# Second layer: edge-weight bias by turned features in every phase, and four tiles by TensorE in every third step

## The diff under test

The bias of the edge weights is no longer added into the weights by a second matmul for each tile. As the bias matrix is the same for all edges, its part of the message is the source features times that matrix: TensorE turns a step's features (`turn_x`), ScalarE copies them out of PSUM (`copy_xt`), and `turn_in` becomes two accumulating matmuls, the message against the identity and the bias matrix against the turned features. In the second layer's phases 2 to 4 and in the last layer every third step (buffer 2) gathers four tiles on TensorE and four by DMA, instead of three and five. Lags in ScalarE's lists change, `turn_out` writes into another bank, and several waits are added.

```diff
 def tiles_by_pe(p, b=0):
     if plain(p):
         return 6 if b == 2 else 5
-    return 2 if p == 1 else 3
+    if p == 1:
+        return 2
+    return 4 if b == 2 else 3
...
+        ps_xt = bank(7, RW + P)[:, RW:RW + P]
+
         def ps_out(p):
-            return bank(7, RW) if p == 1 else bank(5, RW)
+            return bank(5, RW) if plain(p) else bank(7, CH)[:, 2 * RW:3 * RW]
...
-            first = (((0, 1), (2, 3), (4, 6))[b] if plain(p) else (6,))[k // 3]
+            first = (((0, 1), (2, 3), (4, 6))[b] if plain(p) else (6, 5 if p == L3 else 4))[k // 3]
...
+            def copy_xt(p):
+                def copy(s_, h, b, r):
+                    act.wait_ge(xt_ready, s_ + steps_before(p) + 1)
+                    if started(s_, 2):
+                        act.wait_ge(scan_done, s_ + (steps_before(p) - 1))
+                    if started(s_, 3):
+                        act.wait_ge(in_ready, s_ + (steps_before(p) - 2))
+                    s.copy(xt[b], ps_xt).then_inc(xt_copied, 1)
+                return copy
...
                 if p == 1:
-                    half_steps(act, [(gelu1, 0, None), (gelu2, 1, None), (store_h2, 2, None),
+                    half_steps(act, [(gelu1, 0, None), (gelu2, 1, None), (store_h2, 2, None), (copy_xt(p), 6, 0),
                                      (copy_y(p), 10, 0), (store_y(p), 11, 0)])
                 else:
-                    half_steps(act, [(hots_apart(p), 0, 0), (copy_y(p), 10, 0), (hots(p), 1, 0), (store_y(p), 11, 0)])
+                    half_steps(act, [(copy_xt(p), 8, 0), (hots_apart(p), 0, 0), (copy_y(p), 13, 0), (hots(p), 1, 0), (store_y(p), 13, 0)])
...
-            half_steps(act, [(relu3, 2, None), (hots_apart(L3), 0, 0), (copy_y(L3), 12, 0), (hots(L3), 1, 0), (store_y(L3), 13, 0)])
+            half_steps(act, [(relu3, 2, None), (hots_apart(L3), 0, 0), (copy_y(L3), 11, 0), (hots(L3), 1, 0), (store_y(L3), 12, 0)])
...
                     if started(s_, 1) or p > 1:
                         pe.wait_ge(scan_done, n)
-                        if p == 1:
+                        if not plain(p):
                             pe.wait_ge(y_copied, n)
-                    te.transpose(ps_in, sent, ident).then_inc(in_ready, 1)
+                    if p < L2:
+                        pe.wait_ge(xt_copied, n + 1)
+                        te.matmul(ps_in, sent, ident, start=True, stop=False)
+                        te.matmul(ps_in, nw[:, W_EDGE, :], xt[b], start=False, stop=True).then_inc(in_ready, 1)
+                    else:
+                        te.transpose(ps_in, sent, ident).then_inc(in_ready, 1)
+
+                def turn_x(s_, h, b, r, p=p):
+                    n = s_ + steps_before(p)
+                    pe.wait_ge(xg3_loaded[b], rows_in(p, r, b))
+                    pe.wait_ge(pick_done, n + 1)
+                    if started(s_, 1) or p > 1:
+                        pe.wait_ge(xt_copied, n)
+                    if started(s_, 3):
+                        pe.wait_ge(scan_done, n - 2)
+                        pe.wait_ge(y_copied, n - 2)
+                    te.transpose(ps_xt, xg3[:, b, :], ident).then_inc(xt_ready, 1)
 
                 def turn_out(s_, h, b, r, p=p):
...
+                    if p < L2:
+                        pe.wait_ge(xt_copied, min(s_ + 3, S) + steps_before(p) if isinstance(s_, int) else n + 3)
                     te.transpose(ps_out(p), run[b], ident).then_inc(out_ready, 1)
...
-                        te.matmul(o, hb[q][:, k * P:(k + 1) * P], kw3_sb[:, :], start=True, stop=False)
-                        last = te.matmul(o, ones_low[:, :], bias_rows[:, 0, 0:W], start=False, stop=True)
+                        last = te.matmul(o, hb[q][:, k * P:(k + 1) * P], kw3_sb[:, :], start=True, stop=True)
                     last.then_inc(w_ready, 1)
...
                 if p == 1:
                     half_steps(pe, [(first, 0, None), (second, 1, None), (weights, 2, None), (gather, 0, 0),
-                                    (turn_out, 10, 0), (turn_in, 8, 1)])
+                                    (turn_out, 10, 0), (turn_x, 4, 1), (turn_in, 8, 1)])
                 elif p < L2:
-                    half_steps(pe, [(weights, 2, None), (gather, 0, 0), (turn_out, 8, 0), (turn_in, 6, 1)])
+                    half_steps(pe, [(weights, 2, None), (gather, 0, 0), (turn_out, 8, 0), (turn_x, 2, 1), (turn_in, 6, 1)])
```

More of the change, by code:

```diff
@@ L36 @@
 L0, L1, L2, L3 = 0, 1, 1 + DEPTH, 3 + DEPTH
-W_ROOT, W_1A, W_1B, W_2A, W_2B, NWM = 0, 4, 5, 6, 7, 8
+W_ROOT, W_1A, W_1B, W_2A, W_2B, W_EDGE, NWM = 0, 4, 5, 6, 7, 8, 9
 B_ROOT, B_1A, B_1B, B_2A, B_2B, B_BIAS, B_GAMMA, B_BETA, NBR = 0, 4, 5, 6, 7, 8, 9, 10, 11
@@ L297, in gnn_resnorm @@
         hot = [take(NG * (6 if b == 2 else 5) * P // 2).bitcast(bf16) for b in range(3)]
-        apart = take(NG * 3 * P // 2).bitcast(bf16)
+        apart = take(NG * 4 * P // 2).bitcast(bf16)
         picked = take(6 * GF)
@@ L304, in gnn_resnorm @@
         xs_r = take(CH)
+        xt = [take(P) for _ in range(3)]
         yg, agg = take(NF), take(NF)
@@ L356, in gnn_resnorm @@
         msg_ready = sem("msg_ready")
+        xt_ready, xt_copied = sem("xt_ready"), sem("xt_copied")
         in_ready, scan_done, out_ready, y_copied = sem("in_ready"), sem("scan_done"), sem("out_ready"), sem("y_copied")
@@ L676, in gather @@
                             pool.wait_ge(w_free, s_ * 2 + (halves_before(p) - 2))
+                            if p < L2:
+                                pool.wait_ge(xt_ready, s_ + (steps_before(p) - 2))
                     pool.nop(nofuse=True)
@@ L791, in hots_apart @@
             def hots_apart(p):
-                m = tiles_by_pe(p)
                 def stage(s_, h, b, r):
+                    m = tiles_by_pe(p, b)
                     act.wait_ge(key_loaded[b], (turns(p, r, b) + 1) * 16)
@@ L1299, in pick @@
                                 dve.wait_ge(w_free, s_ * 2 + (halves_before(p) - 2))
+                                if p < L2:
+                                    dve.wait_ge(xt_ready, s_ + (steps_before(p) - 2))
                         v.tensor_reduce(xg3[:, b, (R - m) * F:RW].rearrange("p (k f) -> p k f", f=F), pk, X, ALU.add).then_inc(pick_done, 1)
@@ L1450, in outer_first @@
         return np.ascontiguousarray(w.reshape(w.shape[:-1] + (F, F)).swapaxes(-1, -2)).reshape(w.shape)
-    mats = list(a['L1_gnn_root_W']) + [a[f'L2_gnn_{k}'] for k in ('w1a', 'w1b', 'w2a', 'w2b')]
+    mats = list(a['L1_gnn_root_W']) + [a[f'L2_gnn_{k}'] for k in ('w1a', 'w1b', 'w2a', 'w2b')] + [a['L1_gnn_kb3'].reshape(F, F)]
     node_w = np.zeros((P, NWM, P), np.float32)
```

## The computation

```python
w = _kernel_net(edge_attr, kW1, kb1, kW2, kb2, kW3, kb3).reshape(-1, LATENT, LATENT)   # ends in h @ kW3 + kb3
...
for i in range(DEPTH):
    msg = jnp.einsum('ei,eio->eo', nodes[src], w)
    agg = jax.ops.segment_sum(msg, dst, num_segments=n)
    agg = agg * inv_deg
    nodes = jax.nn.gelu(agg + nodes @ root_W[i] + root_b[i])
...
# last layer
w = jax.nn.relu(efeat @ W1 + b1) @ W2 + b2
msg = jnp.einsum('ei,eio->eo', h[src], w.reshape(E, IN_DIM, OUT_DIM))
agg = jax.ops.segment_sum(msg, dst, num_segments=N)
```

## Where the time went without the edit

| | before |
|---|---|
| profiled execution's own time, us | 6844.13 |
| span of the profile, us | 6842.3 |
| TensorE busy | 82% |
| VectorE busy | 87% |
| ScalarE busy | 45% |
| GpSimd busy | 73% |
| bias matmuls of `weights` (L993) | 3232, busy 881.7 us |
| indirect DMAs of the phases (L679) | 3166, busy 3018.0 us |

### One profiled run, no edit

The page is one execution under the profiler, slowest core; times in us unless marked ns, Lnnn a source line. Parts: engine busy times, 40 slices in busy tenths (PEclk is TensorE's granted clock), DMA queues, the critical chain, the costliest instruction groups (busy, mean ns, idle before and its releaser), DMA issues. The chain is left out here.

```text
span 6842.3 us, 149994 instructions
## 1 busy us (share of the span) xinstructions
PE 5576.6 (82%) x42499; PEld 4018.6 (59%) x42499; DVE 5966.8 (87%) x6901; ACT 3076.0 (45%) x5200; POOL 5025.5 (73%) x4657
## 2 busy tenths in 40 slices
PE   5567776767676599997999799979997996968885
PEld 3333333334343366664888588858886896955553
DVE  6799999999999777775999799979997996959996
ACT  4455666666666433332444344435443000015553
POOL 8888777777777566665777677767776776767775
PEclk8788889898989799998999899989998998979998
DMA  4344444454545433332444344434443332322221
GB/s 127 111 140 150 156 162 157 160 159 159 160 158 161 118 99 100 99 99 74 117 117 117 85 113 117 117 84 115 117 118 83 76 78 54 78 43 52 53 52 35
DMA packets 821079, 747.15 MB, mean 109 GB/s; under 512 B 307526, under 2 KB 568513, under 8 KB 820732
## 3 DMA queue, kind: packets, MB, share of 16 engines
q1 hardware_dynamic: 447868, 346.07, 19.2%
q10 hardware_dynamic: 237552, 311.17, 13.0%
q0 software_dynamic: 135568, 88.78, 8.1%
HBM read 427.63 MB, written 317.85 MB: 109 GB/s over the span
## 5 line engine op out<-in xcount | busy, mean ns | idle before, releaser
L679 POOL DMA_INDIRECT xg<-node_table,idx x3166 | 3018.0, 953 | 1181.4 <-issue 867.1
L992 PE MATMUL psum<-kw_sb,arena 128*128 128x256 f32 x6464 | 1802.5, 381 | 0.0
L944 PE MATMUL psum<-arena 128*128 128x144 bf16 x22410 | 1531.1, 228 | 188.5 <-ACT arena L810 121.3
L944 PEld LDWEIGHTS psum<-arena 128*128 128x128 bf16 x22410 | 1448.8, 98 | 295.3 <-issue 240.4
L1320 DVE TENSOR_REDUCE arena<-arena 128x64 f32<-128x1024 f32 x1010 | 1222.1, 1210 | 204.3 <-PE psum L962 203.9
L1311 DVE TENSOR_TENSOR arena<-psum,xg 128x1024 f32<-128x1024 f32 x1010 | 1225.3, 1213 | 94.3 <-PE psum L993 57.5
L562 POOL DMA_INDIRECT xg<-in_x_rep,idx x808 | 1094.1, 1354 | 258.4 <-issue 220.0
L992 PEld LDWEIGHTS psum<-kw_sb,arena 128*128 128x128 f32 x6464 | 993.7, 192 | 384.1 <-issue 96.6
L1151 DVE TENSOR_TENSOR_SCAN arena<-arena 128x1026 f32<-128x1026 f32 x404 | 948.3, 2385 | 99.9 <-POOL arena L573 99.5
L880 PE MATMUL psum<-arena,wa_sb 128*128 128x512 f32 x808 | 577.0, 854 | 488.9 <-DVE arena L1124 486.2
L819 ACT COPY arena<-psum 128x128 f32<-128x128 f32 x707 | 185.9, 263 | 1676.5 <-PE psum L969 1639.6
(11 more groups left out here) (211 smaller groups left out, 6174.4 us busy)
## 6 DMA issues: line engine op xcount, KB each, us to landing
softmax_sums<-arena ACTq DMA_DIRECT2D x202, 1024.0 KB, 5.8
arena<-edge_hidden SPq DMA_DIRECT2D x606, 256.0 KB
arena<-start_mask SPq DMA_DIRECT2D x202, 256.0 KB, 3.8
edge_hidden<-arena ACTq DMA_DIRECT2D x202, 256.0 KB
xg<-node_table,idx POOLq DMA_INDIRECT x3166
running_sums<-arena ACTq DMA_DIRECT2D x707, 64.0 KB
arena<-src_key SPq DMA_DIRECT2D x404, 96.0 KB
arena<-ef_parts SPq DMA_DIRECT2D x1212, 21.0 KB
```

The lines of the kernel that those rows point to most:

```text
L679: pool.indirect_dma_start(xg3[:, b, k * F:(k + 1) * F], None, tables[p], bass.IndirectOffsetOnAxis(ap=idx3[:, b, k:k + 1], axis=0)).then_i ...
L944: last = te.matmul(ps_g(p, b, k), hot[b][:, (j * m + k) * P:(j * m + k + 1) * P], xs[part][:, j * GF:(j + 1) * GF], start=(j == 0 and part ...
L992: te.matmul(o, hb[q][:, k * P:(k + 1) * P], kw3_sb[:, :], start=True, stop=False)
```

## On the chip

New time over old: 1.1569, so slower.

The changed kernel takes 7914.09 us (median of 4 runs, 7901.33 to 7922.71) against 6839.73 us before: a ratio of 1.1569, 95% interval 1.1547 to 1.159. It is slower by 1074 us.

A forecast was written before the change was run, and what follows sets the result against it. The prediction took a loop through ScalarE's copy, TensorE's weights and the key loads to bound phases 2 to 4. Its sum was 6840 + 710 - 55, about 7495 us, range 7310 to 7660.

The forecast's parts named there:

- The loop: Phases 2 to 4: copy_y behind hots_apart closes a loop of 8.45 us, about 8.6 every third step; some 710 us more.
- The clock, the term that failed: Inside the loop of phases 2 to 4: turn and two matmuls about 0.7 us, four weight matmuls without bias 1.8 us.
- The last layer: Last layer (phase 7): gains some 10 us.
- Phase 1: Phase 1: no keys on ScalarE's path, TensorE busy throughout; saves about 0.45 us in 101 steps, 45 us.
- The bound without the loop: Phases 2 to 4, if copy_y never holds TensorE: VectorE's work bounds the step near 6.13 us.
- The other side: Keys reach ScalarE early enough that copy_y never holds TensorE: kernel about 6745 us; faster by over 0.2% given 0.09.

## Looking back

### Why the prediction was right in direction and too small

The main cause of the measured 1074 us is the order of ScalarE's list in phases 2 to 4, together with the new waits of TensorE. The copy of a step's turned sums was moved behind the one-hot distances of a step six later; these wait for keys that are loaded only after TensorE's weights; and TensorE now waits for the copy before it makes the next weights. With the copy alone moved ahead of the distances, all else as changed, the kernel took 6885.93 us, and phases 2 to 4 fell from 3130.8 to 2111.1 us.

- *The loop.* The prediction read it from the old trace, 8.45 us a step, or 8.6 with the larger distances of every third step, against 6.25 us. The mechanism was right. A step with three tiles in which the clock stayed up took 8.61 us, where 8.45 was forecast. With the wait filled by matmuls that nobody reads, which held the clock, eight steps in a row took 8.92 us each with four tiles in every third step, and nine steps 8.75 with three tiles throughout: the term was some 0.3 us a step too small. With three tiles most of that lies between the turn and the issue of the next keys, 3.60 to 3.90 us where the sum has about 3.4. With the clock held, phases 2 to 4 took 798 us more than before, against 710 forecast. One link is only implied in the prediction: the keys' own wait is long over, and they follow the weights because SyncE issues the load of the hidden edge features ahead of them; in 400 us SyncE's queue waited 298.4 us for the weights, all of it ahead of that load.
- *The clock, the term that failed.* The prediction priced the turn, the two matmuls and the four weight matmuls at about 0.7 and 1.8 us, their durations at full clock, though its own loop left TensorE idle for over 2 us ahead of them in every step. In eight of 12 steps in a row they took 4.15 to 4.94 us in place of that 2.5, in the other four 2.64 to 2.84. After a wait of 2.44 us the weights alone took 2.98 us in place of 1.89, and the granted clock of phase 2 was 0.87, a mix of 2.4 and 1.2 GHz, where it was 1.00 before. All of it lies inside the loop, so it counted in full. With 24 unread matmuls in the wait the clock was 0.99 and the kernel 273 us faster, 7640.67 us; 261.8 of these lie in phases 2 to 4. The Trainium skill, page "TensorE: Matmul & The Clock Gate", section "HAM oscillation — how this bites in real kernels", describes a loop whose waits throttle TensorE so that every burst starts at half clock. The trace agrees in part: the weights ran slow in eight of the 12 steps and at full clock in four, and `turn_x` itself, first after the wait, took 0.30 us in ten of the 12, as it did with the clock held.
- *The last layer.* A gain of some 10 us was forecast, without its working. It became 39 us slower, and with three tiles throughout it took 723.4 us, as before. A gather of 36 matmuls takes 2.42 us between VectorE's two products, where 27 take 1.85. VectorE's pick waited 28.7 us in 300 us for it, and GpSimd then waited 45.8 us for VectorE, against 2.0 before. The price of the larger gather between two waits was missing from this term.
- *Phase 1.* Forecast 45 us of gain, measured 42.9: TensorE bounds it, it lost eight bias matmuls a step, and no keys are on ScalarE's path there.
- *The bound without the loop.* The prediction put it at 6.13 us a step with four tiles, set by VectorE's work. With the copy moved ahead, phases 2 to 4 took 2111.1 us, 40 more than before, and with three tiles as well 2083.6. So even in a good order the fourth tile cost 27.5 us: GpSimd waited 26.0 us in 400 for VectorE's products, against 1.5 with three tiles.

The forecast that was 419 us short thus misses mainly by the clock, 261.8 us, then by the size of the loop, 88, and by the last layer, 49.

The other side, that the keys come early enough, did not happen: ScalarE waited 1659.5 us for keys in the kernel after.

The waits of TensorE that close the loop ask for a copy whose data it does not use. In the code the messages, the turned features and the turned sums now share a PSUM bank. The Trainium skill, page "PSUM — Partial Sum Buffer", section "PSUM bank collisions raise a hardware error", asks for semaphores between engines by bank and not by address; no run here shows such a collision. Whether the new order would have cost as much without these waits was not run, and neither was a load of the keys ahead of the hidden features.

### What to carry to other kernels

Where engines run fixed lists in order, changing a stage's lag changes what stands ahead of it: follow the chain from the wait that it feeds, through what is listed before it, on the queue that issues the loads too, back to the engine that waits, and see whether it closes within one step. If it closes, add up the loop from the old trace, but price TensorE's part behind a wait at the lower clock too. A tile moved from a saturated engine to another pays only if the other's longer piece does not lie between two waits.

### What was not expected of the hardware

One short wait in each step of 8.6 to 10 us went with a clock that dropped in many steps: 0.87 in the mean, and 0.99 with 24 matmuls of 128x144 in the wait (1.66 us). The length of the single wait did not sort the steps. After waits of 1.64 and 1.72 us the weights took 3.25 and 3.26 us, and after one of 3.40 us they took 1.89. What decides was not found here. With three tiles throughout, so with less work, it was lower still, 0.83, and the kernel was no faster: 7913.8 against 7914.09 us. With the wait filled the three tiles did save 82 us, 7558.72 against 7640.67.
